# Rearranging normalisation, sums, routing and weight requests between two layers of an eight-core kernel

## The diff under test

Chunk 0 is normalised at units 118 to 124 in place of 118 to 125, with three pairs at 118 and at 124; the second statistics move from unit 126 to 125. Chunk 1 is normalised from unit 125, with eight pairs by unit 128, four (8 to 11) set between the steps of routing chunk 0, and the last four at 129 and 130. The fourth statistics move from unit 146 to 148, and the pairs of chunk 3 start at 149 in place of 147. GpSimd asks for weights ahead of its sums of a unit, for all tiles whose last use lies before that unit; formerly it asked behind the sums, for tiles last used up to that unit.

```diff
-STATS_AT = (117, 126, 137, 146, 195, 212, 253)
+STATS_AT = (117, 125, 137, 148, 195, 212, 253)
...
 for _p in range(16):
-    NORM_AT.setdefault(118 + _p // 2, []).append((0, _p))
+    NORM_AT.setdefault((118, 118, 118, 119, 119, 120, 120, 121, 121, 122, 122,
+                        123, 123, 124, 124, 124)[_p], []).append((0, _p))
     NORM_AT.setdefault(138 + _p // 2, []).append((2, _p))
-    NORM_AT.setdefault(147 + _p // 2, []).append((3, _p))
-for _p in range(6):
-    NORM_AT.setdefault(126 + _p // 2, []).append((1, _p))
-for _p in range(9, 16):
-    NORM_AT.setdefault(129 + (_p - 9) // 2, []).append((1, _p))
+    NORM_AT.setdefault(149 + _p // 2, []).append((3, _p))
+for _p in range(8):
+    NORM_AT.setdefault(125 + _p // 2, []).append((1, _p))
+for _p in range(12, 16):
+    NORM_AT.setdefault(129 + (_p - 12) // 2, []).append((1, _p))
...
             for no in POOL_SUMS:
-                sums(no)
-                while LAST_OF_TILE[KT + done - NW] <= no:
+                while LAST_OF_TILE[KT + done - NW] < no:
                     load_w(1, done)
                     done += 1
+                sums(no)
...
                 if ph == 1 and n == 0 and tc == 0:
-                    for p in (6, 7, 8):
-                        normalise(1, p)
+                    normalise(1, 8)
                     copy_logits(0)
+                    normalise(1, 9)
                     route(0)
+                    normalise(1, 10)
                     weigh(0)
+                    normalise(1, 11)
```

## What the kernel has to compute

```python
x = layernorm(x + einsum('bsk,nk->bsn', x, W0 * block_mask) + bias0)   # layer 0, W0 4096x4096
logits = x @ Wr.T                        # 8 experts, the top 2 are kept and renormalised to w
h = einsum('ti,eri->ter', x, A)          # rank 16 for each expert
lora = einsum('ter,te,eor->to', h, w, Bm) * 2.0
x = layernorm(x + x @ Wb.T + bias + lora)                              # layer 1, Wb 4096x4096
```

## Baseline

| | |
|---|---|
| median of 3 runs | 2030.08 us |
| lowest of them | 2028.75 us |
| profiled execution, its own time | 2028.95 us |
| its span (slowest core) | 2027.4 us |
| spans of the 8 cores | 2019.1 to 2027.4 us |
| busy: TensorE / VectorE / ScalarE / GpSimd | 1890.9 / 1020.0 / 207.8 / 145.8 us |
| share of TensorE line L465 in the chain that ended last | 83% |
| granted TensorE clock, 1100 to 1120 us / 1140 to 1160 us | 1.00 / 0.77 |

### Profiler output for the unedited kernel

How to read it: one execution, slowest core, us unless ns; L and a number is a source line. 1 busy time by engine, 2 the same in 40 slices (tenths; PEclk the granted TensorE clock), 3 DMA queues, 4 the chain that set the end, 5 groups by cost and what they waited for, 6 DMA issues and landing times.

```text
span 2027.4 us, 25169 instructions; the slowest of 8 cores (2019.1 to 2027.4 us)
## 1 busy us (share of the span) xinstructions
PE 1890.9 (93%) x8796; PEld 854.6 (42%) x8796; DVE 1020.0 (50%) x1355; ACT 207.8 (10%) x327; POOL 145.8 (7%) x234
## 2 busy tenths in 40 slices
PE   2379999999999999999899899999999999999993
PEld 0134444444444444444344344444444444444442
DVE  1333555545555545658655785233335656633255
ACT  0000000000000000010101100000001010000014
POOL 1200000000000000013111000000000000000000
PEclk9889999999999999999999899999999999999995
DMA  9998888888888888998728254354455868853419
GB/s 156 180 186 136 127 111 111 110 122 120 117 111 109 111 121 121 136 190 179 173 66 142 59 103 88 76 104 78 85 108 134 179 160 186 192 97 67 83 47 285
DMA packets 125549, 256.68 MB, mean 127 GB/s; under 512 B 18544, under 2 KB 84336, under 8 KB 113008
## 3 DMA queue, kind: packets, MB, share of 16 engines
q0 software_dynamic: 27936, 154.22, 46.2%
q1 hardware_dynamic: 65232, 67.29, 19.4%
q10 hardware_dynamic: 32256, 33.57, 5.3%
HBM read 333.71 MB, written 58.72 MB: 194 GB/s over the span
## 4 chain that ended last, share of the span: by engine, by line
PE 86%; DVE 6%; DMA 4%; issue 1%; ACT 1%; ACTq 1%; POOL 0%; DVEq 0%; SPq 0%; POOLq 0%
PE pm L465 83%; DMA X<-xk 2%; DVE X L619 2%; DVE tmp L615 2%; DMA wt<-w 1%; ACT X L815 1%; PE pm L441 1%; PE ph L406 1%; DMA wt<-wb 1%; DVE stg L573 1%; ACTq L819 1%; DMA ovB<-X 1%; DVE bs L531 0%; PE pstB L392 0%; PE pstA L390 0%
## 5 line engine op out<-in xcount | busy, mean ns | idle before, releaser
L465 PE MATMUL pm<-X,wt 128*128 128x512 bf16 x8192 | 1809.8, 381 | 81.8 <-DVE wt L546 46.9
L465 PEld LDWEIGHTS pm<-X,wt 128*128 128x128 bf16 x8192 | 803.8, 98 | 1067.0 <-issue 115.6
L569 DVE SCALAR_TENSOR_TENSOR stg<-pm,bat,ovB 128x512 bf16<-128x512 f32 x128 | 96.1, 751 | 403.4 <-PE pm L465 352.7
L796 ACT ACTIVATE sq<-stg 128x512 f32<-128x512 bf16 x192 | 121.0, 630 | 1271.5 <-DVE stg L569 886.6
L592 DVE TENSOR_TENSOR S<-S,sq 128x512 f32<-128x512 f32 x230 | 159.2, 692 | 22.6 <-issue 3.1
L531 DVE TENSOR_REDUCE bs<-ovA 128x2 f32<-128x2048 bf16 x64 | 143.5, 2278 | 14.7 <-DMA ovA<-mask 14.7
L573 DVE SCALAR_TENSOR_TENSOR stg<-pm,bft,X 128x512 bf16<-128x512 f32 x64 | 48.0, 750 | 186.9 <-PE pm L441 178.9
L573 DVE SCALAR_TENSOR_TENSOR X<-pm,bft,X 128x512 bf16<-128x512 f32 x64 | 48.1, 751 | 185.0 <-PE pm L441 184.1
L584 DVE TENSOR_TENSOR S<-S,stg 128x512 f32<-128x512 f32 x168 | 116.4, 693 | 29.4 <-DVE stg L569 19.4
L256 POOL DMA_DIRECT2D wt<-wb x64 | 34.1, 532 | 808.7 <-PE pm L441 779.0
L245 POOL DMA_DIRECT2D ovA<-mask x64 | 34.0, 531 | 717.1 <-DVE bs L531 716.3
(11 more groups left out here) (67 smaller groups left out, 281.0 us busy)
## 6 DMA issues: line engine op xcount, KB each, us to landing
wt<-wb POOLq DMA_DIRECT2D x64, 1056.0 KB, 9.2
ovA<-mask POOLq DMA_DIRECT2D x64, 512.0 KB, 8.0
wt<-w POOLq DMA_DIRECT2D x32, 1024.0 KB, 15.1
X<-xk POOLq DMA_DIRECT2D x32, 512.0 KB, 39.5
ovB<-X SPq DMA_DIRECT2D x512, 32.0 KB, 7.4
rdr<-stg ACTq DMA_DIRECT2D x128, 128.0 KB, 8.4
X<-rdr SPq DMA_DIRECT2D x32, 512.0 KB, 9.9
out<-ovA SPq DMA_DIRECT2D x64, 256.0 KB, 6.4
```

Source lines behind the costliest of these rows:

```text
L465: mm = t.matmul(bank[:, :], w[:, kt * 128:(kt + 1) * 128], xt(tc, kt), start=(kt == 0), stop=(ph == 0 and kt == KT - 1))
L569: v.scalar_tensor_tensor(dst, bank[:, :], bat[:, n:n + 1], xres[i % NXR], ALU.add, ALU.add).then_inc(s_evict, 1)
L796: sc.activation(sq[i % NSQ][:, :], src, AF.Square).then_inc(s_sq, 1)
```

## Expected

TensorE was taken to set the pace, with waits of 20.7 us. Four vanishing waits (18.0 us) less one growing (2.5 us) leave 15.5 us; with 7 us of clock, 22 us: 2008 us, range 2001 to 2019 us.

## Timing with the edit

Change in run time: -1.0%.

The changed kernel takes 2009.66 us (median of 4 runs) against 2030.42 us before: the ratio is 0.9899 with a 95% interval of 0.9876 to 0.9921, 20.8 us less. Two of the runs behind these medians, one of each kernel, were disturbed on one die; the ratio leaves them out. The profiled run took 2010.38 us; its slowest core is core 0, where it was core 1 before.

A forecast was written before the change was run, and what follows sets the result against it.

The forecast's parts named there:

- the largest term: Fourth statistics: TensorE's 9.6 us wait for the pairs of chunk 2 goes, as two units later is 13.8 us later.
- The clock: Lower granted clock behind TensorE's long waits: slower matmuls there go with the waits, 7 us counted as won.
- VectorE's backlog: Before the fourth statistics: VectorE falls about 1 us behind per unit while it also adds the sums.
- the low-rank product's wait: Chunk 1 ends its pairs by about the start of unit 133, so this 3.0 us wait goes.
- the router's: One pair, not three, between eviction 128's group and the copy of the logits: the router's 3.2 us wait goes.
- the wait of the second statistics: Behind eviction 124 three pairs end near 961 us: the wait grows from 2.7 to 5.2 us, costing 2.5 us.
- The step that failed: Clock behind two waits: some 3 us followed the low-rank wait and 1.7 us the router's.
- The weight request: Fifth weight tile of layer 1: requested some 5 us earlier, ahead of unit 134's sums, so its 2.2 us go.
- The strongest objection: Denser VectorE work delays evictions and chunk 1's statistics, with a clock drop; gains behind unit 133 eaten, near 2036 us.

## Review

### Why the prediction was right

The forecast was 2008 us, 22 us less than before; measured were 2009.66 us, 20.8 us less. The direction, the places and the largest term were right. The clock was oversized: about 3 of the 7 us counted for it were not there on the median core. All sizes had been read from core 1, the slowest core before. On that core they nearly held: its stretch got 22.6 us shorter, where 22 were forecast; on the median core it was 18.2 us. That the total came so near is in part luck, because core 1 was both the core that was read and the core that set the time.

**The main cause** is the move of the fourth statistics by two units. TensorE had stood still for 9.6 us in the middle of unit 146. VectorE, which there adds the sums besides evicting and normalising, needs 7.88 us a round against TensorE's 7.12 us a unit and so fell 5.3 us behind; the other 4.3 us came from the last two pairs, which end later than the middle of unit 146 even without a lag. With this move alone in the kernel before, the time was 2017.68 us against 2029.93, 12.3 of the 20.8 us, and TensorE waited nowhere else instead. The prediction said 9.6 us of wait and about 3 us of clock behind it. It held; the clock was 1.5 to 2.9 us by core, shown by filling that wait with 40 useless matmuls, which made the kernel no slower (2027.90 us) and the statistics behind it twice as fast. VectorE's backlog had been put at 1 us a unit; it is 0.76. Two units had been put at 13.8 us; they are 14.2, because a unit of layer 1 has a 33rd matmul. The reserve is now 4.6 us.

**Chunks 0 and 1.** The prediction had the low-rank product's wait (3.0 us) and the router's (3.2 us) vanish and the wait of the second statistics grow from 2.7 to 5.2 us. All three came: both waits are gone, and the third is 5.43 us. The low-rank product has room to spare: on core 0 the last pair ends at 1028.41 us, the product starts at 1028.93, and its last two matmuls, the ones that had waited for that pair, start some 6.5 us later still. With the new places of the pairs of chunks 0 and 1 and of the second statistics, and nothing else of the change, the stretch from the first statistics to unit 148 took 5.0 us less at the median, and the median was 2025.18 us against 2029.93, though the ratio (interval 0.9959 to 1.0050) doesn't settle it.

**The step that failed** is the clock in this part: the prediction counted 3 us as won behind the low-rank wait and 1.7 us behind the router's, and nothing as lost behind the second statistics, whose wait had just been doubled in the same sum. The router's 1.7 us held, at 1.7 to 3.0 us by core. The low-rank product's 3 us were the value of core 1 alone: the matmuls behind that wait had been 2.8 us too slow there, 1.6 us on four cores and not at all on three. And the longer wait carries its own slow matmuls: filling it with 20 matmuls took a further 2.4 to 3.1 us off the stretch. In the kernel before, the shorter wait at this place had cost 1.7 us of clock on four cores and none on the others. Of the 4.7 us counted, about 1.5 us were left (5.0 us of stretch less 3.5 us of waits). In all, 7 us of clock were forecast; what each core's stretch lost beyond its waits is 2.6 to 7.4 us, 4.0 us at the median, and core 1 has the 7.4.

**The weight request** was forecast as 2.2 us, the wait of that same core. On three of the eight cores there had been no such wait, and on the others it was 1.3 to 2.2 us (on two of these the profile names an eviction as the releaser), so on the median core the term is smaller. But the metric is the slowest core, and the three with the longest of these waits (2.2, 2.0 and 1.8 us) were the three slowest, at 2027.4, 2026.6 and 2025.4 us. With the old order put back into the new kernel it took 2012.35 us, 2.7 us more, or 4.3 us more when each kernel is set against the runs of the kernel before that were made beside it; the intervals overlap, so the size is open. The forecast price without clock was right for the kernel before: there the 17 matmuls behind this wait took 3.83 us, their time at full clock, on all five cores that waited. With chunks 0 and 1 at their new places and the old order of requests, three runs have seven cores that waited 2.0 us or more here, and on all seven these matmuls were slower, for example 5.51 us behind 2.54 us of waiting, a price of 4.2 us. Five cores that waited 1.5 to 1.9 us show 3.83 us. In the kernel before with the fourth statistics moved alone, even a wait of 2.88 us cost none. Why a wait of this length costs clock in one arrangement and not in the other isn't shown.

**The strongest objection**, that denser work on VectorE would delay the evictions and lose what was won, didn't come about: VectorE's work is the same (1019.6 against 1020.0 us busy), the stretch got shorter on every core, and the only wait of TensorE on it in this stretch is the one of 5.43 us.

The granted clock is one of two levels here: 15 matmuls of 512 columns take 3.40 us at a granted clock of 1.00, 2.4 GHz, and the slow statistics took twice the fast ones at 0.50, 1.2 GHz. The Trainium skill, in "TensorE: Matmul & The Clock Gate", section "What's actually happening", says that the clock is set by how busy TensorE has been and knows these two states; the runs with the filled waits agree, with 1.0 to 1.1 against 1.9 to 2.0 us for the same statistics.

### What to carry to other kernels

When a scheduling change is costed by waits, price each wait at its length plus the slow matmuls behind it, and do so for waits that grow as well as for those that vanish; here a wait of 9.6 us cost 1.5 to 2.9 us beyond its length, and one of 5.4 us 2.4 to 3.1 us. Read that price on every core: behind a wait of 3.0 us it was 0 on three cores and 2.8 us on one. Where one engine's round is a little longer than the other's (7.88 against 7.12 us), give it units without the extra work before the point where both must meet: two units removed the largest wait of this part of the kernel. Count with the lag also the time of the last piece of work before that point, here 4.3 of the 9.6 us. With a metric of the slowest core, look at every core's waits before sizing a term: the three cores with the longest wait for the tile were the three slowest. No run tells whether the new places of chunk 1 could do with the second statistics left at unit 126, one unit (6.9 us) later than now. That is more than the wait of 5.4 us, but the pairs of chunk 1 would start later by it.

### What the runs showed that was not expected

Useless work can make the kernel faster: with 20 matmuls more in the middle of a wait, the kernel after took 2005.51 us in one run against its 2009.66. One run is thin, but the stretch from the first statistics to unit 148 was 2.4 to 3.1 us shorter on all eight cores.

A large part of the spread between cores comes from the clock behind waits and the wait for the tile. The stretch from the first statistics to unit 148 spread over 6.2 us between the cores before, 0.7 us after, and under 0.1 us once the last long wait was filled too. A wait of 2.7 us (the second statistics before) was followed by statistics of 1.10 and 1.02 us on core 0, and of 1.10 and 1.86 us on core 1, so a short wait costs clock on some cores and not on others; behind the waits of 5.4 and 9.6 us the first of the two sums took 2.04 or 2.05 us on every core.

All 8 cores ran dense matmuls at a mean granted clock of 0.967 to 0.981 in the profiled runs. The Trainium skill, in "TensorE: Matmul & The Clock Gate", section "Seeing it yourself", expects 13/16 of the clock once three cores of a die run dense matmuls. By that, 32 matmuls of 512 columns would take an estimated 8.5 us; the traces have a pace of 6.91 us per 32, so in these runs the measurement and the page differ.
